# A vision tower on eight cores: fillers without gaps in the front, an epsilon inside the last square, thinner fillers behind layer 0, and other places and owners for the weight splits of layer 0

## The chip, the cores and the metric

One Trainium2 chip, all 8 cores. Each core computes one image of the batch of 8 by itself with the same program and the same weights; nothing passes between cores. The metric is the device time of one execution, in microseconds, of the slowest core. The kernel before takes 191.89 us (median of 3 runs, 191.62 to 193.89).

## The reference, cut to what matters

```
h  = patches(x) @ W + b + pos                    # 64 tokens of 192, two class tokens ahead: S = 66, D = 192
h  = h + complex_attention(layernorm(h))         # 12 heads of 16: scores = |q k*|, softmax, context
x  = layernorm(h);  bias = relative_position_bias
for i in range(4):                               # layers; 1 and 3 have experts
    nx = rmsnorm(x, ln1[i])                      # 12 heads of 64: q, k, v are 192 -> 768
    x  = x + softmax(q k^T + bias) v @ attn_o[i]
    nx = rmsnorm(x, ln2[i])
    y  = relu(nx @ ffn_wi[i]) @ ffn_wo[i]
    if i in (1, 3):                              # all experts are computed, the two largest gates count
        y = y + sum over 8 experts e of cw[:, e] * (gelu(nx @ w1[e]) @ w2[e])
    x = x + y
out = h + rmsnorm(x, ln_f)                       # rmsnorm(x, w) = w * x * rsqrt(mean(x*x) + 1e-6)
```

All of it is float32.

## The kernel before, in words

The program is written in five instruction streams, one per engine, with every wait written by hand (`wait_ge` on a semaphore); each engine works its stream strictly in order. There are 66 rows on the partitions for row work and 128 for transposed work, one tile of rows for the whole image.

**Weights.** Every weight matrix of the layers is a packed tile of 128 x 1152 f32 (576 KB) that SyncE loads in a fixed order, `WEIGHTS`. For the matmuls a weight w is used as two parts, high and low, which together carry its float32 value: ScalarE writes the high part (a copy into fp32r, `high_parts`, L757 to L766), and VectorE or GpSimd subtracts it from the original (`low_parts`, L274 to L283, the subtraction is L281). All weights but the four `attn_o` are split and are numbered by their place in `SPLITS`: 0 and 1 are q and k of layer 0 (first and second halves of the heads), 2 is its v, 3 and 4 its FFN; 5, 6, 7 are q, k, v of layer 1, 8 to 25 its FFN and experts; 26 to 30 are layer 2; 31 on is layer 3. Here "split 6" means weight 6 of that list. `LOW_BY_POOL` says which low parts are GpSimd's. Raw weights wait in 8 slots, split ones in 10; the load of split m waits for the low part of split m - 8 (L324), and SyncE's queue takes loads strictly in turn. Splits 6 and 7 are loaded into the memory of the patch weights and of the complex attention's weights.

**How far each engine splits at which place** is written in tables. ScalarE's are `HIGHS[layer]`, five marks: before k is scaled, between the halves of k, after the context, before the FFN's activation, after it. GpSimd's are `POOL_LOWS[layer]`, three: after the first norm's root, after the inverse sums of the softmax are ready (`diag_ready`), after the second norm's root. VectorE's are `DVE_LOWS[layer]`, one mark, after the second norm's root; and within the expert blocks both go on by `ahead(layer, e)`, VectorE at the end of block e, GpSimd from the moment the expert weights are known (`cw_ready`, L400).

**Front.** TensorE embeds the patches (L481 to L492), VectorE centres the rows, TensorE multiplies by the complex weights (L501 to L507), and squares, magnitudes, softmax and context follow (L516 to L549, L798 to L811, L987 to L1010). Beside it the position bias is made: a small product (L484) is copied by VectorE (`bias_columns`, L909), stored to DRAM by SyncE and read back in another shape (L332 to L335). SyncE stores it after the third weight is issued and waits for the store before it issues the load back and every later weight. GpSimd splits the bias into two parts (L375 to L377). The square root of a norm is GpSimd's too, in two instructions, an add of epsilon and a power (`inverse_root`, L348).

**Fillers.** `warmth(n, bank)` (L419) is n products of a tile of zeros (128 x 512, bf16) into a bank that nobody reads. They stand at fixed places of TensorE's stream, between waits, and run whether or not the data behind them has come.

**Layers.** A layer begins with two transposes of the rows (`x_transposes`); ScalarE takes the first 128 columns (`x_main`, L749), VectorE the rest (`x_tail`); q and k come in two halves, and between them ScalarE scales k, copies transposed tiles and splits weights. In layer 0 VectorE also scales h, which the residual needs later, ahead of the first q (L1018). The expert blocks run as `turn(e)` (transposes of the hidden rows), `w1` of block e + 2, `w2` of block e - 1; `turn(e)` waits until VectorE has taken the low part of the hidden rows of block e - 1 (L689).

## Time and profile before

| | us |
|---|---|
| median of 3 runs | 191.89 |
| profiled execution | 192.59 |
| its span (slowest core, core 0) | 191.0 |
| spans of the 8 cores | 186.5 to 191.0 |
| TensorE busy | 174.4 (91%) |
| GpSimd busy | 121.4 (64%) |
| ScalarE busy | 116.3 (61%) |
| VectorE busy | 107.5 (56%) |
| loaded from DRAM | 35.01 MB |

The span runs from the first to the last instruction of a core; the profiled execution's time lies 1.6 us above its longest span. Busy time counts instructions that work, not waits, and a busy TensorE includes the fillers. Engines are named PE (TensorE), PEld (its weight loads), DVE (VectorE), ACT (ScalarE), POOL (GpSimd) and SP (SyncE); Lnnn is a line of the kernel; times inside a trace are from the start of that core's span.

### The profile page before, as it was taken

The page shows a single profiled execution, that of the slowest core. Times are in us where ns is not written, and L with a number is a line of the kernel's source. Part 1 is how long each engine was busy: PE and PEld are TensorE (multiplying, and loading weights), DVE is VectorE, ACT ScalarE, POOL GpSimd, SP SyncE. Part 2 cuts the span into 40 slices and gives each one's busy share as a digit, 9 for nine tenths or more (in the row PEclk, how much of TensorE's full clock was granted, in tenths as well). Part 3 has the DMA queues.
Part 4 walks back from the last instruction along what each step waited for, and adds up shares of the span by engine and source line. Part 5 has one row for each costly group of instructions (what it writes and reads, how often), then busy time and mean ns, then how long its engine had stood idle before and what let it go on. Part 6 is the DMA issues. An engine that isn't in the chain of part 4 may idle for free.

```text
span 191.0 us, 4662 instructions; the slowest of 8 cores (186.5 to 191.0 us)
## 1 busy us (share of the span) xinstructions
PE 174.4 (91%) x1489; PEld 120.9 (63%) x1489; DVE 107.5 (56%) x256; ACT 116.3 (61%) x190; POOL 121.4 (64%) x84
## 2 busy tenths in 40 slices
PE   5895997799989989999999999898999999999990
PEld 1532563476656766677788967665576668778890
DVE  0134973236333273889999723632327389999562
ACT  3017975456767666599765746676567469993200
POOL 5010135950899955079999949599895408999601
PEclk9999696589999999999999999999999999999999
DMA  4993999993176574308999997635846330820000
GB/s 102 247 293 111 202 299 329 320 362 140 20 225 179 197 219 145 137 5 236 282 291 331 338 353 254 219 109 196 233 153 237 127 125 10 258 106 3 0 3 11
DMA packets 9979, 35.36 MB, mean 185 GB/s; under 512 B 1973, under 2 KB 2595, under 8 KB 9957
## 3 DMA queue, kind: packets, MB, share of 16 engines
q1 hardware_dynamic: 9957, 35.07, 59.0%
q8 instruction: 13, 0.21, 0.4%
q14 instruction: 9, 0.07, 0.1%
HBM read 35.01 MB, written 0.06 MB: 184 GB/s over the span
## 4 chain that ended last, share of the span: by engine, by line
PE 65%; DMA 12%; issue 5%; POOL 5%; SPq 4%; DVE 3%; ACT 3%; POOLq 0%; ACTq 0%; DVEq 0%
PE big L410 46%; PE sc L410 10%; PE tp L473 7%; DMA tokw<-weights 7%; DMA bias_rows<-bias_cols 5%; POOL split L281 4%; SPq L329 2%; ACT v_tok L747 1%; DVE rc L928 1%; DVE inv_diag L1030 1%; SPq L307 1%; ACT hid L858 1%; POOL rstd L350 1%; PE tp L468 0%; PE tp L410 0%
## 5 line engine op out<-in xcount | busy, mean ns | idle before, releaser
L281 POOL TENSOR_TENSOR split<-raw,split 128x1152 fp32r<-128x1152 f32 x27 | 81.2, 3032 | 10.2 <-DVE cw L947 6.0
L744 ACT ACTIVATE split<-raw 128x1152 fp32r<-128x1152 f32 x40 | 45.1, 1162 | 5.4 <-DMA raw<-weights 5.4
L410 PE MATMUL big<-split,xT_hi 128*66 128x384 f32 (+1 forms) x192 | 36.6, 364 | 2.7 <-ACT xT_hi L747 2.7
L281 DVE TENSOR_TENSOR split<-raw,split 128x1152 fp32r<-128x1152 f32 x13 | 26.2, 2024 | 2.2 <-POOL rstd L350 1.0
L410 PEld LDWEIGHTS big<-split,xT_hi 128*66 128x66 f32 (+1 forms) x192 | 16.6, 140 | 16.9 <-issue 14.2
L410 PE MATMUL big<-split,hidT_hi 128*66 128x192 f32 x240 | 25.4, 255 | 0.8 <-ACT hidT_hi L744 0.8
L410 PEld LDWEIGHTS big<-split,hidT_hi 128*66 128x66 f32 x240 | 21.7, 137 | 5.0 <-issue 4.8
L281 POOL TENSOR_TENSOR split<-wc_sb,split 128x1152 fp32r<-128x1152 f32 x6 | 18.2, 3032 | 8.1 <-DVE cw L947 6.1
L410 PE MATMUL big<-split,xT_lo 128*66 128x384 f32 (+1 forms) x96 | 21.3, 347 | 0.0
L410 PE MATMUL big<-warm 128*128 128x512 bf16 x56 | 18.5, 461 | 1.7 <-POOL warm L352 1.7
L858 ACT ACTIVATE hid<-big,rstd 66x384 f32<-66x384 f32 x20 | 10.7, 577 | 11.1 <-PE big L410 8.7
L410 PE MATMUL big<-split,hidT_lo 128*66 128x192 f32 x120 | 14.0, 252 | 0.0
L1064 DVE CAST hidT_hi<-tp 128x198 fp32r<-128x198 f32 x36 | 11.3, 355 | 4.3 <-PE tp L473 3.9
L924 DVE TENSOR_TENSOR hidT_lo<-tp,hidT_hi 128x198 fp32r<-128x198 f32 x40 | 12.5, 353 | 2.0 <-ACT hidT_hi L744 2.0
L1022 DVE TENSOR_SCALAR q_tok<-big,rstd 66x384 f32<-66x384 f32 x8 | 4.9, 613 | 15.1 <-PE big L410 15.1
L281 POOL TENSOR_TENSOR split<-tokw,split 128x1152 fp32r<-128x1152 f32 x3 | 8.0, 2651 | 7.5 <-DVE inv_diag L1030 7.5
L473 PE MATMUL tp<-ident,hid 66*128 66x66 f32 x120 | 11.3, 228 | 0.8 <-ACT hid L858 0.8
L349 POOL TENSOR_SCALAR rstd<-ms 66x1 f32<-66x1 f32 x9 | 1.9, 215 | 15.6 <-ACT sq L778 15.3
L410 PEld LDWEIGHTS big<-split,hidT_lo 128*66 128x66 f32 x120 | 11.7, 137 | 0.0
L410 PE MATMUL sc<-split,xT_hi 128*66 128x384 f32 (+1 forms) x64 | 11.7, 352 | 0.0
L473 PEld LDWEIGHTS tp<-ident,hid 66*128 66x128 f32 x120 | 9.6, 142 | 3.1 <-issue 2.9
L410 PEld LDWEIGHTS big<-split,xT_lo 128*66 128x66 f32 (+1 forms) x96 | 9.6, 140 | 2.6
(157 smaller groups left out, 272.4 us busy)
## 6 DMA issues: line engine op xcount, KB each, us to landing
raw<-weights SPq DMA_DIRECT2D x40, 576.0 KB, 5.8
tokw<-weights SPq DMA_DIRECT2D x6, 576.0 KB, 4.3
wc_sb<-weights SPq DMA_DIRECT2D x6, 576.0 KB, 4.9
o_raw<-weights SPq DMA_DIRECT2D x4, 576.0 KB, 9.0
wc_sb<-wcomplex SPq DMA_DIRECT2D x1, 768.0 KB, 7.0
tokw<-tok_w SPq DMA_DIRECT2D x3, 192.0 KB, 4.5
bias<-bias_rows SPq DMA_DIRECT2D x1, 204.2 KB
patch_sb<-patches SPq DMA_DIRECT2D x1, 198.0 KB, 2.7
```

The source lines that it names most:

```text
L281: engine.tensor_tensor(w[:, 1, :], raw[m % RAW_SLOTS][:, 0:SLOT], w[:, 0, :].bitcast(F32), ALU.subtract).then_inc(lo_ready[parity], 1)
L307: sp.dma_start(tokw_sb[:, ks, :], tok_w[:, ks, :]).then_inc(in_tok[part], 16)
L329: sp.dma_start(raw[m % RAW_SLOTS][:, 0:SLOT], weights[at]).then_inc(w_loaded[m % RAW_SLOTS], 16)
L350: return nc.gpsimd.tensor_tensor(dst, dst, exponent[:, :], ALU.pow)
L410: return nc.tensor.matmul(out_ap, lhsT, rhs, start=first, stop=last, **kw)
L473: last = nc.tensor.transpose(bank_ap[:, n * S:(n + 1) * S], src[:, j * 128:(j + 1) * 128], ident[0:S, 0:S])
L744: return nc.scalar.activation(dst, src, ACT.Copy)
L747: return nc.scalar.activation(dst, src, ACT.Identity, scale=scalar)
L858: nc.scalar.activation(hid[n % 2][:, b * HALF:(b + 1) * HALF], hid_banks(e)[b][0:S, 0:HALF], ACT.Gelu if e else ACT.Relu, scale=rstd[:, k: ...
L924: return nc.vector.tensor_tensor(dst, whole, hi.bitcast(F32), ALU.subtract)
L1022: nc.vector.tensor_scalar(tok["q"][:, half * HALF:(half + 1) * HALF], big[2 * half][0:S, 0:HALF], rstd[:, k:k + 1], None, ALU.mult).then_i ...
L1064: nc.vector.tensor_copy(hi[:, part_of[part], :], tiles(tp[part])).then_inc(hTd_ready, 1)
```

## The change

- **Start.** The tile of zeros is written by VectorE, no longer by GpSimd. TensorE starts with 12 fillers in a row (before: 6, the small bias product, 2 more); the bias product moves behind the patches' products, and its copy moves from VectorE to ScalarE.
- **Front fillers.** Two more ahead of the transposes of q; 26 between the scores and the first transposes of the probabilities, in seven lots (before 16 in six); 2 (before 1) ahead of the context; in layer 0 7 and 2 (before 4 and 1) behind the bias products.
- **Splits.** In the front ScalarE makes the high parts of split 0, then 1, then 2 to 5 ahead of layer 0's rows (before: 0 and 1, then 2, then 3 to 6). VectorE makes the low parts of 0, then 1, and that of 2 now behind the roots, ahead of q (before all three in the front). Splits 6 and 13 pass from GpSimd to VectorE: 6 behind layer 0's second root, 13 behind layer 1's, and so 14 goes into the first expert block. GpSimd makes 3, 4 ahead of the softmax's sums, 5 behind them, 7 and 8 behind the second root (before 3 to 5; 6, 7; 8, 9), waits there until split 6's low part is done, and has one less of them at each mark of layer 1. ScalarE's marks in layers 1 and 3 move by one the same way, and one mark of layer 2.
- **Bias.** GpSimd makes its high part once the second subtraction of the row maxima is done; its low part passes to VectorE.
- **Scaling of h** in layer 0 passes from VectorE to ScalarE, right behind `x_main`.
- **Thinner fillers.** 3 to 1 and 2 to 1 around the transposes, 3 to 2 before the dense FFN's transposes, in layers 1 to 3; 4 to 2 at the head of layer 2.
- **End.** GpSimd writes sqrt(D * epsilon) into a spare column of h, ScalarE squares 193 columns instead of 192, so that the mean square holds epsilon, and the root is one power instead of an add and a power.

```diff
-LOW_BY_POOL = {m for m in range(len(SPLITS)) if 3 <= m < 14 or 27 < m < 40 or m % 2 and m > 14}
-POOL_LOWS = ((6, 8, 10), (13, 14, 14), (32, 34, 36), (39, 40, 40))
-DVE_LOWS = (3, 15, 28, 41)
-HIGHS = ((8, 9, 11, 12, 14), (15, 16, 18, 18), (32, 33, 35, 36, 38), (39, 40, 42, 42))
+LOW_BY_POOL = {m for m in range(len(SPLITS)) if 3 <= m < 13 and m != 6 or 27 < m < 40 or m % 2 and m > 14}
+POOL_LOWS = ((5, 6, 9), (12, 13, 13), (32, 34, 36), (39, 40, 40))
+DVE_LOWS = (7, 14, 28, 41)
+HIGHS = ((8, 9, 11, 12, 13), (14, 15, 17, 18), (32, 33, 35, 36, 37), (38, 39, 41, 42))
...
             pool.wait_ge(bias_loaded, 16)
-            done(nc.gpsimd.tensor_copy(bias_split[:, 0], bias[:, :]))
-            pool.wait_ge(pT_ready, 2)
-            nc.gpsimd.tensor_tensor(bias_split[:, 1], bias[:, :], bias_split[:, 0].bitcast(F32), ALU.subtract).then_inc(bias_ready, 1)
+            pool.wait_ge(sub_ready, 2)
+            nc.gpsimd.tensor_copy(bias_split[:, 0], bias[:, :]).then_inc(bias_hi_ready, 1)
...
+                        if layer == 0:
+                            pool.wait_ge(*low_done(6))
                         split_at = low_parts(nc.gpsimd, pool, 1, split_at, POOL_LOWS[layer][2])
...
             k = NORMS - 1
+            pool.wait_ge(xt_full, 2 * k)
+            nc.gpsimd.memset(h_pad[:, D:D + 1], float(D * EPS_RMS) ** 0.5).then_inc(eps_ready, 1)
             pool.wait_ge(ms_ready, k - 1)
-            inverse_root(rstd[:, k:k + 1], ms[:, k:k + 1], EPS_RMS).then_inc(rstd_ready, 1)
+            nc.gpsimd.tensor_tensor(rstd[:, k:k + 1], ms[:, k:k + 1], exponent[:, :], ALU.pow).then_inc(rstd_ready, 1)
...
             pe.wait_ge(warm_ready, 1)
-            warmth(6, big[0])
-            pe.wait_ge(in_bias, 16)
-            mm(tp[1][0:H, 0:BIAS_COLS], rel_sb[:, :], oneh_sb[:, :], True, True).then_inc(bias_full, 1)
-            warmth(2, big[0])
+            warmth(12, big[0])
...
+            pe.wait_ge(in_bias, 16)
+            mm(tp[1][0:H, 0:BIAS_COLS], rel_sb[:, :], oneh_sb[:, :], True, True).then_inc(bias_full, 1)
             warmth(6, big[0])
...
+            warmth(2, sc[0])
             pe.wait_ge(qa_ready, 1)
...
             pe.wait_ge(v_ready, 1)
-            warmth(5, big[3])
+            warmth(6, big[3])
+            pe.wait_ge(csq_ready, 2)
+            warmth(4, big[3])
             pe.wait_ge(csq_ready, 4)
             warmth(3, big[3])
             pe.wait_ge(mag_ready, 2)
             warmth(3, big[3])
             pe.wait_ge(root_ready, 2)
+            warmth(4, big[3])
+            pe.wait_ge(sub_ready, 1)
+            warmth(4, big[3])
+            pe.wait_ge(sub_ready, 2)
             warmth(2, big[3])
-            pe.wait_ge(sub_ready, 1)
-            warmth(2, big[3])
-            pe.wait_ge(sub_ready, 2)
-            warmth(1, big[3])
...
-                    warmth(4, big[0])
+                    warmth(7, big[0])
                     pe.wait_ge(cvar_ready, 2)
-                    warmth(1, big[0])
+                    warmth(2, big[0])
                 else:
-                    warmth(4 if layer - 1 in MOE_LAYERS else 2, big[0])
+                    warmth(2, big[0])
                 x_transposes(k, h_pad)
-                warmth(2, big[0])
+                warmth(1 if layer else 2, big[0])
...
-            split_at = high_parts(split_at, 7)
+            split_at = high_parts(split_at, 6)
 
             for layer in range(LAYERS):
                 k = ln_no(layer, 1)
                 x_main(k)
                 if layer:
                     mean_square(k)
+                else:
+                    act.wait_ge(rstd_ready, 2)
+                    act.wait_ge(xt_full, 4)
+                    scaled(h[:, :], h[:, :], rstd_ln[:, 1:2]).then_inc(h_scaled, 1)
...
-            mean_square(NORMS - 1)
+            act.wait_ge(eps_ready, 1)
+            act.wait_ge(*residual_done(NORMS - 1))
+            nc.scalar.activation(sq_eps[:, :], h_pad[:, 0:D + 1], ACT.Square, scale=float(D) ** -0.5,
+                                 accum_out=ms[:, NORMS - 1:NORMS]).then_inc(ms_ready, 1)
...
-            split_at = low_parts(nc.vector, dve, 0, split_at, 3)
+            split_at = low_parts(nc.vector, dve, 0, split_at, 2)
+            dve.wait_ge(bias_hi_ready, 1)
+            nc.vector.tensor_tensor(bias_split[:, 1], bias[:, :], bias_split[:, 0].bitcast(F32), ALU.subtract).then_inc(bias_ready, 1)
...
                 x_tail(k)
+                dve.wait_ge(rstd_ready, k + 2)
                 if layer == 0:
-                    dve.wait_ge(rstd_ready, 2)
-                    done(nc.vector.tensor_scalar(h[:, :], h[:, :], rstd_ln[:, 1:2], None, ALU.mult))
-                dve.wait_ge(rstd_ready, k + 2)
+                    split_at = low_parts(nc.vector, dve, 0, split_at, 3)
```

## Rows read from the trace of the kernel before

**Rows 1.** Cores view: microseconds from first to last instruction, mean granted clock.

```profile
core 0: 191.0 us, clock 0.962
core 7: 190.9 us, clock 0.980
```

**Rows 2.** Chain of work that ended last, core 0: start us, us, what.

```profile
6.89 10.38 DMA bias_rows<-bias_cols
```

**Rows 3.** Timeline, ScalarE of core 7: start us, us, operation, [idle before <-releaser].

```profile
32.32 1.17 ACT L744 ACTIVATE split<-raw 128x1152 fp32r<-128x1152 f32 x1 [1.28 <-DMA raw<-weights]
...
34.89 0.30 ACT L747 ACTIVATE xT_hi<-tp,feat_sb 128x66 fp32r<-128x66 f32 x1
...
37.86 0.58 ACT L747 ACTIVATE k_tok<-big,rstd 66x384 f32<-66x384 f32 x1 [0.78 <-PE big L410]
...
41.42 0.57 ACT L747 ACTIVATE k_tok<-big,rstd 66x384 f32<-66x384 f32 x1
...
51.66 0.32 ACT L747 ACTIVATE xT_hi<-tp,feat_sb 128x66 fp32r<-128x66 f32 x1 [0.78 <-PE tp L466]
```

**Rows 4.** SyncE's issue of splits 8 and 9, and split 8's time to landing, core 7.

```profile
22.91 1.40 SPq L329 DMA_DIRECT2D raw<-weights  x2
...
raw<-weights SPq DMA_DIRECT2D x1, 576.0 KB, 16.3
```

**Rows 5.** The same of core 0, and its second scaling of k.

```profile
22.73 1.30 SPq L329 DMA_DIRECT2D raw<-weights  x2
...
raw<-weights SPq DMA_DIRECT2D x1, 576.0 KB, 15.1
...
41.63 0.57 ACT L747 ACTIVATE k_tok<-big,rstd 66x384 f32<-66x384 f32 x1
```

**Rows 6.** Windows, core 7: us, busy PE, PEld, DVE, ACT, POOL; granted clock, DMA.

```profile
36.50:39.90 3.40, 3.40 (x18) 2.42 (x18) 0.72 (x2) 1.17 (x2) 3.40 (x2) 0.50 0.99 391
```

**Rows 7.** Timeline of GpSimd, core 7, layer 0: low parts of splits 3, 4 and 5.

```profile
33.84 7.88 POOL L281 TENSOR_TENSOR split<-raw,split 128x1152 fp32r<-128x1152 f32 x3
```

**Rows 8.** Timeline of VectorE, GpSimd, TensorE, core 0, layer 1's FFN and experts.

```profile
76.63 1.36 DVE L281 TENSOR_TENSOR split<-tokw,split 128x1152 fp32r<-128x1152 f32 x1 [1.01 <-POOL rstd L350]
...
82.49 0.64 DVE L1064 CAST hidT_hi<-tp 128x198 fp32r<-128x198 f32 x2 [0.17 <-DVE cw L947]
...
87.95 2.23 DVE L281 TENSOR_TENSOR split<-raw,split 128x1152 fp32r<-128x1152 f32 x1 [0.17 <-ACT split L744]
...
82.52 2.69 POOL L281 TENSOR_TENSOR split<-wc_sb,split 128x1152 fp32r<-128x1152 f32 x1 [6.06 <-DVE cw L947]
85.16 11.30 POOL L281 TENSOR_TENSOR split<-raw,split 128x1152 fp32r<-128x1152 f32 x3
...
85.56 0.54 PE L473 MATMUL tp<-ident,hid 66*128 66x66 f32 x6
```

**Rows 9.** Timeline of VectorE and TensorE, core 0, end of layer 1's experts.

```profile
105.29 0.64 DVE L1064 CAST hidT_hi<-tp 128x198 fp32r<-128x198 f32 x2
...
106.81 0.54 PE L473 MATMUL tp<-ident,hid 66*128 66x66 f32 x6
```

**Rows 10.** Timeline of GpSimd, core 0, layer 0's second root.

```profile
53.72 0.22 POOL L349 TENSOR_SCALAR rstd<-ms 66x1 f32<-66x1 f32 x1
```

**Rows 11.** Timeline of GpSimd and VectorE, core 0, layer 1's attention.

```profile
60.95 7.87 POOL L281 TENSOR_TENSOR split<-raw,split 128x1152 fp32r<-128x1152 f32 x3
...
68.62 0.62 DVE L1030 TENSOR_TENSOR inv_diag<-ident,rc 66x396 f32<-66x396 f32 x1
```

**Rows 12.** Timeline of TensorE, core 0: fillers at the start and ahead of layer 2.

```profile
1.73 2.72 PE L410 MATMUL big<-warm 128*128 128x512 bf16 x6 [1.73 <-POOL warm L352]
...
111.02 1.04 PE L410 MATMUL big<-warm 128*128 128x512 bf16 x4
```

**Rows 13.** Timeline of GpSimd, core 0, the last root.

```profile
187.64 0.21 POOL L349 TENSOR_SCALAR rstd<-ms 66x1 f32<-66x1 f32 x1 [7.93 <-ACT sq L778]
188.00 0.56 POOL L350 TENSOR_TENSOR rstd<-rstd,exponent 66x1 f32<-66x1 f32 x1
```

More of the change, by code:

```diff
@@ L152, in vit_tower @@
         xT_hi, xT_lo = sb("xT_hi", [128, 2, S], F32R), sb("xT_lo", [128, 2, S], F32R)
-        sq = sb("sq", [S, D])
+        sq, sq_eps = sb("sq", [S, D]), sb("sq_eps", [S, D + 1])
         stats, mv = sb("stats", [S, 2, 6]), sb("mv", [S, 2, 2])
@@ L195, in vit_tower @@
         hi_ready, lo_ready = sem("hi_ready"), [sem("lo_by_dve"), sem("lo_by_pool")]
+        bias_hi_ready, h_scaled = sem("bias_hi_ready"), sem("h_scaled")
+        eps_ready = sem("eps_ready")
         gate_hi_ready, gate_lo_ready = sem("gate_hi_ready"), sem("gate_lo_ready")
@@ L350, in inverse_root @@
                 return nc.gpsimd.tensor_tensor(dst, dst, exponent[:, :], ALU.pow)
-            nc.gpsimd.memset(warm[:, :], 0.0).then_inc(warm_ready, 1)
             nc.gpsimd.memset(exponent[:, :], -0.5)
@@ L541, in _ @@
                 probs_T(g)
-            warmth(1, big[3])
+            warmth(2, big[3])
             for g in range(2):
@@ L660, in _ @@
                 k = ln_no(layer, 2)
-                warmth(3, sc[1])
+                warmth(1 if layer else 3, sc[1])
                 x_transposes(k, h_pad)
-                warmth(2, sc[1])
+                warmth(1 if layer else 2, sc[1])
                 def dense_rows_out():
@@ L668, in dense_rows_out @@
                     firsts, seconds = range(KT // 2), range(KT // 2, KT)
-                    warmth(3, sc[0])
+                    warmth(2 if layer else 3, sc[0])
                     pe.wait_ge(hid_a_ready, hid_a_count(layer, 0))
@@ L783, in _ @@
             table_of(ACT.Sqrt)
+            act.wait_ge(bias_full, 1)
+            copy(bias_cols[:, :], tp[1][0:H, 0:BIAS_COLS]).then_inc(bias_cols_ready, 1)
             x_main(0)
@@ L786, in _ @@
             copy(gate_split[:, 0], gate[:, :, :, :]).then_inc(gate_hi_ready, 1)
-            split_at = high_parts(0, 2)
+            split_at = high_parts(0, 1)
             act.wait_ge(rstd_ready, 1)
@@ L796, in _ @@
             scaled(tok["v"][:, 0:D], big[3][0:S, 0:D], rstd_ln[:, 0:1]).then_inc(v_ready, 1)
-            split_at = high_parts(split_at, 3)
+            split_at = high_parts(split_at, 2)
             for g, where in enumerate((sc[0], sc[1], big[0], big[1])):
@@ L966, in add_block @@
                 dve.wait_ge(acc_done, n + 1)
-            bias_columns()
+            nc.vector.memset(warm[:, :], 0.0).then_inc(warm_ready, 1)
             dve.wait_ge(in_rows, 16)
@@ L985, in _ @@
             nc.vector.tensor_copy(kT2[:, :, 0, :], tp[1][:, 0:CT * S].rearrange("p (j n) -> p j n", j=CT)).then_inc(kTd_ready, 1)
-            split_at = low_parts(nc.vector, dve, 0, 0, 2)
+            split_at = low_parts(nc.vector, dve, 0, 0, 1)
             for g in range(4):
@@ L1038, in _ @@
                 dve.wait_ge(o_full, layer + 1)
+                dve.wait_ge(h_scaled, 1)
                 rows_for(ln_no(layer, 2), h_pad, o_added, lambda out, cols, twice: nc.vector.tensor_tensor(
```

3 lines of the change are left out of this document (removed).

## The prediction, before the changed kernel ran

> **What bounds the kernel now.** I read the cores first. They run 186.5 to 191.0 us, and the latest two end together [rows 1], so what counts is the slowest core's own delay. From the second scaling of k in layer 0 to the end it takes 191.0 - 41.63 = 149.4 us on core 0 and 190.9 - 41.42 = 149.5 on core 7 [rows 1, 3, 5]: behind that point the cores are alike, ahead of it they differ.
>
> There, the chain of waits begins with the loads. SyncE issues the store of the bias at 6.89 and it is through 10.38 us later, because it stands behind the big loads in one queue [rows 2]; only then go out the load back and all further weights. The timeline of ScalarE shows what waits for them: on core 7 the high part of split 5 starts at 32.32 on the landing of its load, split 6 follows, and only then are the rows taken, at 34.89 [rows 3]. k is scaled at 37.86 and 41.42, and the second norm's rows follow at 51.66 [rows 3]. Between the two scalings ScalarE makes the high part of split 8. Its load was issued at 22.91 and took 16.3 us, so it landed at 39.2 [rows 4]; on core 0 at 22.73 + 15.1 = 37.8 [rows 5]. The windows show why core 7 needs 3.56 us between the scalings: from 36.5 to 39.9 TensorE is busy all the time at a granted clock of 0.50, the lower of its two levels, 1.2 GHz [rows 6].
>
> **The front: first landing, then clock.** The change lets ScalarE take the rows ahead of split 6, so at 32.32 + 1.17 = 33.5 on core 7, 1.4 us sooner [rows 3]. Splits 6 and 7 move behind them, ahead of k, so this alone doesn't bring k. SyncE's order of loads isn't touched. The bias store is issued later, as its product comes behind the patches, but it stands in the same place of the queue and its 10.38 us are a wait for the loads ahead, so it should land as now [rows 2]. Hence split 8 lands at 39.2 on core 7 as before, and the second k can't be scaled ahead of 39.2 + 1.17 = 40.4, 1.0 us sooner than now [rows 3, 4]. On core 0 the bound is 37.8 + 1.2 = 39.0, 2.6 us sooner [rows 5]. What comes ahead (12 fillers at the start, q a copy earlier, the bias's low part on VectorE, h scaled by ScalarE) is hidden behind these landings: it costs nothing, and gains nothing. It would be bare if the rows came later than 33.5.
>
> A new wait stands in VectorE's stream here: the low part of split 2, ahead of q. Alone such a subtraction takes 1.36, beside GpSimd's 2.23 [rows 8]. It starts when the root is done, and so does GpSimd's lot of splits 3 and 4, which begins at 33.84 now [rows 7]. By 2.23, q starts at 36.1, hidden. The rows show more, though: GpSimd's three take 11.30, or 3.77 each, so one ends at 85.16 + 3.77 = 88.93; VectorE's, issued at 87.95, ends at 90.18, 1.25 behind that [rows 8]. So it waited out GpSimd's whole instruction and then ran. In layer 0 GpSimd's takes 7.88 / 3 = 2.63 [rows 7], and q would start at 33.84 + 2.63 + 1.36 = 37.8, as now. The Trainium skill says the same in SBUF — State Buffer, section Who interferes with whom: of a GpSimd instruction that reads SBUF and a VectorE one with two SBUF inputs, the one issued first holds the shared ports to its end, and the other is blocked. By that rule the front's gain on core 7 would be only what the clock gives; by the plain 2.23 it is 1.0. I take 1.0: the root itself should come earlier, since one copy of 1.17 [rows 3] less stands ahead of q in the front. The bounds are 0 and 1.0 on core 7, 2.6 on core 0.
>
> **Layer 0's FFN and layer 1's attention.** GpSimd makes two low parts behind the sums now, and its add for the second root starts at 53.72 behind them [rows 10]; with one, it is ready 2.63 sooner than that, and the mean square decides. But split 6 now stands on VectorE behind the root, 1.36 [rows 8], ahead of the second half of the hidden rows, and GpSimd waits for it before 7 and 8. So the gain of at most 1 us is eaten on VectorE, and GpSimd's lot of three in layer 1, which ends at 60.95 + 7.87 = 68.82, comes about 0.5 later. VectorE's product for the inverse sums stands at 68.62, 0.62 long, right at that end [rows 11]; it has two inputs in SBUF and would wait for the lot. From -0.3 to +0.5; I take +0.2.
>
> **The experts of layer 1.** Split 14 moves into VectorE's first block, one subtraction more: 1.36, and GpSimd starts that much later if VectorE is first. GpSimd works there without a gap (11.30 for three), so it hardly catches up, and VectorE waits for it in every block [rows 8]. At the end, VectorE takes block 7's hidden rows at 105.29; that, 0.64, and the low parts, about as long, leave 0.3 to TensorE's next transposes at 106.81, which wait for them [rows 9]. So 0 to 1.36 - 0.3 = 1.1; I take 0.4, since the transposes come in pairs only at this end.
>
> **The rest.** A filler takes 0.26 at the upper clock (four in 1.04) and 0.45 at the start (six in 2.72) [rows 12]. Two fewer at the head of layer 2 give 2 x 0.26 = 0.5 at most, and nothing if the rows come late; I take 0.2. Elsewhere the thinner fillers are costed at nothing: they lie beside VectorE's rows; without that cover each would be worth 0.26. The last root loses its add: 188.00 less 187.64, 0.36 [rows 13]; one more column squared is nothing. The marks moved in layers 2 and 3 put copies where ScalarE waits: 0. SyncE's queue is moved past too: the loads of splits 13, 14 and 22 wait for the low parts of 5, 6 and 14, which come later, the last by 82.49 - 76.63 = 5.9 and its own 1.36 [rows 8], and every later load stands behind them. But the eight raw slots hold four blocks of two splits, at GpSimd's pace of 3.77 a block some 15 us; so this is hidden, and what isn't would show as ScalarE waiting for a load.
>
> **The sum** on core 7: -1.0 + 0.2 + 0.4 - 0.2 - 0.36 = -0.96, so 189.9. Core 0 gets to 188.5, so core 7 becomes the last, and the slowest core gains 191.0 - 189.9 = 1.1. The profiled execution took 192.59, 0.70 above the median; from it this gives 191.5, and from the median, which counts, **190.8 us**.
>
> **Rivals.**
> - *The front gives nothing on the latest core* (0.18): split 2 waits out GpSimd's instruction, q comes at 37.8 and the low clock falls on the same stretch. For it: rows 7 and 8. Against it: GpSimd makes two low parts there, not three. Without the 1.0 the time is 191.8.
> - *Core 7's late landing is an accident* (0.24): elsewhere 37.8 is the latest, the gain is core 0's 2.6, and the experts hide split 14: -2.6 + 0.2 - 0.2 - 0.36 = -3.0, 188.9; with layer 0's FFN at its good end, 188.4. Against it: both late cores stand at the same end now by different causes.
> - *Slower: GpSimd takes the ports first in the experts* (0.11). When the expert weights are known, VectorE's next instruction starts at 82.49 and GpSimd's at 82.52, 0.03 apart [rows 8]. If GpSimd holds the ports, split 14 waits to 85.21, ends at 86.5, and with the hidden rows behind it, 1.2, TensorE's transposes of 85.56 start 2.1 later. 190.8 - 0.4 + 2.1 = 192.5. It decides as soon as those 0.03 turn.
> - *Slower by more: fillers at the low clock* (0.05). 39 fillers stand ahead of layer 0's rows instead of 24, in order and unconditional. At 0.45 for 0.26 each costs 0.19; the landing hides some 1 us and the gain another 1.1, so from the eleventh slow one on it is a loss; all 39 give 191.9 + 28 x 0.19 = 197.2.
>
> **The numbers.** The forecast has 0.42, with a range of its own from 190.0 to 191.6. To hold 8 in 10 the range goes from 188.4 (the second rival's good end) to 192.7 (the third). A change below 2%, 188.05 to 195.7, can't be told from none here. Faster than that is a part of the second rival and of what I have not seen: 0.12. Slower is the fourth: 0.04. Within: 0.84.
>
> **What would show it.** The front: core 7's second k right behind split 8's copy, and TensorE's granted clock at 1.00 between 30 and 40. Split 2: its duration beside GpSimd, near 1.4, 2.2 or 4. Layer 1: the product for the inverse sums longer than 0.62. The experts: split 14 ahead of GpSimd's first, and a gap ahead of the last transposes. The end: no add. I would be wrong if the loads themselves land at other times, or if some layer behind the first loses its clock.

## The result: slower, 197.3 us, because one core loses its clock in layer 0

The changed kernel takes 197.33 us (median; 196.79 to 198.04) beside 192.5 us for the kernel before in the same comparison. The ratio is 1.026, with a 95% interval from 1.020 to 1.033. The forecast was 190.8 us, with a range up to 192.7. Here and below a median is over all executions of a kernel, while a ratio leaves out those that lie over 1.5% above the kernel's fastest or in which one half of the chip is slower than the other.

The profiled execution took 196.79 us. Its cores view, four of the eight cores (microseconds, mean granted clock):

```profile
core 0: 195.2 us, clock 0.952
core 1: 192.3 us, clock 0.979
...
core 5: 193.1 us, clock 0.968
...
core 7: 189.6 us, clock 0.991
```

Core 7, for which the forecast's sum was made, is 1.25 us faster than before [rows 1]. Core 0 is 4.2 us slower, and has the lowest clock. In the four further executions the last core was core 1 (196.5 us), core 7 (195.6), core 2 (195.4) and core 5 (195.9), each time with a mean clock of 0.952. So it is no property of one core: in each of these five executions some core falls far behind, and the slowest sets the time.

The timeline of core 0 in layer 0 shows where this begins (start us, us, engine, operation, in brackets the idle time before and what ended it):

```profile
32.57 6.35 POOL L283 TENSOR_TENSOR split<-raw,split 128x1152 fp32r<-128x1152 f32 x2
...
32.79 3.65 DVE L283 TENSOR_TENSOR split<-raw,split 128x1152 fp32r<-128x1152 f32 x1 [1.17 <-POOL rstd L384]
36.36 0.60 DVE L1034 TENSOR_SCALAR q_tok<-big,rstd 66x384 f32<-66x384 f32 x1
...
32.99 0.92 PE L414 MATMUL big<-split,xT_hi 128*66 128x384 f32 x4
37.11 0.56 PE L477 MATMUL tp<-ident,q_tok 66*128 66x66 f32 x3 [3.19 <-DVE q_tok L1034]
...
39.93 0.58 ACT L753 ACTIVATE k_tok<-big,rstd 66x384 f32<-66x384 f32 x1 [0.28 <-PE big L414]
...
55.30 0.32 ACT L753 ACTIVATE xT_hi<-tp,feat_sb 128x66 fp32r<-128x66 f32 x1 [2.33 <-PE tp L470]
```

Read it from the top. GpSimd starts split 3 at 32.57, VectorE its low part of split 2 at 32.79, 0.22 later. VectorE's takes 3.65 us instead of 1.36 [rows 8]: GpSimd's first subtraction is over at 35.22, and VectorE's ends 1.22 behind that. Only then comes q, at 36.36. TensorE, whose products for q had long been done, idles 3.19 us ahead of q's transposes. From the second k to the second norm's rows it is then 55.30 - 39.93 = 15.37 us, where it was 51.86 - 41.63 = 10.23.

The windows of core 0, and below it the same stretch of core 7 (us from:to, length, busy PE, PEld, DVE, ACT, POOL with instructions, granted clock, DMA share, GB/s):

```profile
27.00:36.30 9.30, 5.78 (x32) 2.65 (x30) 6.66 (x12) 5.96 (x8) 5.86 (x8) 1.00 1.01 329
36.40:53.40 17.00, 16.29 (x116) 12.11 (x117) 5.57 (x13) 8.33 (x14) 5.14 (x2) 0.50 0.41 132
...
36.60:53.40 16.80, 15.62 (x147) 10.10 (x145) 8.15 (x20) 10.61 (x21) 6.15 (x4) 1.00 0.52 175
```

Up to 36.3 core 0's TensorE has the upper clock and is busy 5.78 of 9.30 us; from 36.4 to 53.4 it has the lower one (0.50, 1.2 GHz) and is busy nearly throughout, with 116 instructions where core 7 at 1.00 gets through 147. The kernel before had its low stretches ahead of 40, the last of them on six cores at 28 to 33, on cores 0 and 7 up to 40 [rows 6]; here they reach into layer 0's attention, where TensorE is busy nearly throughout and the work simply takes longer. All cores at once, from the two traces (us):

| core | rows taken, before / after | second k, before / after | second k to second norm's rows, before / after | end, before / after |
|---|---|---|---|---|
| 0 | 34.20 / 30.73 | 41.63 / 39.93 | 10.23 / 15.37 | 191.0 / 195.2 |
| 1 | 32.69 / 31.08 | 38.14 / 40.28 | 10.08 / 10.56 | 187.5 / 192.3 |
| 2 | 32.82 / 30.27 | 39.17 / 39.77 | 10.24 / 11.39 | 188.6 / 191.0 |
| 3 | 33.90 / 32.59 | 39.23 / 39.81 | 10.24 / 11.24 | 188.6 / 190.9 |
| 4 | 32.90 / 30.86 | 39.50 / 39.42 | 10.25 / 11.26 | 188.9 / 190.6 |
| 5 | 33.32 / 31.50 | 39.25 / 39.00 | 10.24 / 14.18 | 188.7 / 193.1 |
| 6 | 31.86 / 30.15 | 37.20 / 39.61 | 10.22 / 11.42 | 186.5 / 190.8 |
| 7 | 34.89 / 32.29 | 41.42 / 39.60 | 10.24 / 10.15 | 190.9 / 189.6 |

The rows come 1.3 to 3.5 us sooner on every core. The second k levels out between 39.0 and 40.3, since on every core it stands behind q's transposes, and so behind split 2: cores 0 and 7 gain 1.7 and 1.8 us, cores 1 and 6 lose 2.1 and 2.4. Then seven of eight cores pay for the clock: 0.5 to 1.2 us on five, 3.9 and 5.1 on two. TensorE's idle time ahead of q's transposes is 3.2 to 3.5 us on cores 0, 1, 2, 4 and 6, 1.9 to 2.1 on cores 3 and 5, and 0.54 on core 7, the one core without a low stretch behind it. Core 7 had its low stretch sooner, from 33.2 to 36.6 behind 1.44 us of idle time ahead of its rows' products; at that clock they took so long that little of the wait for q was left.

Behind layer 0's attention a smaller loss stands on every core. Core 7, timeline of layer 1:

```profile
58.93 0.22 POOL L351 TENSOR_SCALAR rstd<-ms 66x1 f32<-66x1 f32 x1
...
59.83 7.87 POOL L283 TENSOR_TENSOR split<-raw,split 128x1152 fp32r<-128x1152 f32 x3
...
60.80 0.37 PE L477 MATMUL tp<-ident,q_tok 66*128 66x66 f32 x3 [0.37 <-DVE q_tok L1034]
...
66.95 1.17 DVE L1042 TENSOR_TENSOR inv_diag<-ident,rc 66x396 f32<-66x396 f32 x1
...
68.27 0.56 PE L414 MATMUL sc<-inv_diag,ones 66*64 66x198 f32 x4 [0.39 <-DVE inv_diag L1042]
...
81.06 1.36 DVE L283 TENSOR_TENSOR split<-tokw,split 128x1152 fp32r<-128x1152 f32 x1 [0.17 <-DVE cw L958]
82.33 0.63 DVE L1077 CAST hidT_hi<-tp 128x198 fp32r<-128x198 f32 x2
...
106.28 0.56 PE L477 MATMUL tp<-ident,hid 66*128 66x66 f32 x6 [0.81 <-DVE hidT_lo L935]
```

GpSimd's add for layer 1's first root stands at 58.93, straight behind its low part of split 8, so q comes late and TensorE idles 0.37. VectorE's product for the inverse sums takes 1.17 where it took 0.62 [rows 11], since GpSimd's lot of three, from 59.83, ends only at 67.7; TensorE idles 0.39. Between the rows of layer 1's two norms lie 16.09 us instead of 15.51. In the experts the added split 14 stands at 81.06 ahead of the hidden rows, and its 1.36 come out as 0.81 idle us of TensorE ahead of the last transposes: 37.97 us to layer 2's rows instead of 37.45. At the end, 40.35 us instead of 40.58.

### The profile page after: what moved, and what is told of

Same layout as the page of the kernel before. It is cut to its first block, busy times and chain, and to the rows that moved or that the text cites. A ratio compares the mean times of both kernels' runs of the same rounds, so it can differ in the third digit from the quotient of the medians.

```text
span 195.2 us, 4681 instructions; the slowest of 8 cores (189.6 to 195.2 us)
## 1 busy us (share of the span) xinstructions
PE 177.2 (91%) x1495; PEld 123.2 (63%) x1495; DVE 113.7 (58%) x258; ACT 117.4 (60%) x192; POOL 117.0 (60%) x80
## 4 chain that ended last, share of the span: by engine, by line
PE 64%; issue 10%; DVE 9%; POOL 8%; ACT 3%; DMA 3%; SPq 1%; POOLq 0%; DVEq 0%; ACTq 0%
PE big L414 44%; PE sc L414 11%; PE tp L477 7%; POOL split L283 4%; DMA rows_sb<-rows 3%; DVE rc L939 1%; POOL rstd L352 1%; DVE inv_diag L1042 1%; POOL bias_split L377 1%; PE tp L482 1%; DVE split L283 1%; ACT v_tok L753 1%; DVE mag L1001 1%; SPq L309 1%; DVE q_tok L1034 1%
## 5 line engine op out<-in xcount | busy, mean ns | idle before, releaser
L283 POOL TENSOR_TENSOR split<-raw,split 128x1152 fp32r<-128x1152 f32 x26 | 79.8, 3087 | 20.0 <-DVE inv_diag L1042 14.0
L750 ACT ACTIVATE split<-raw 128x1152 fp32r<-128x1152 f32 x40 | 45.6, 1162 | 5.1 <-DMA raw<-weights 5.1
L414 PE MATMUL big<-split,xT_hi 128*66 128x384 f32 (+1 forms) x192 | 36.3, 364 | 1.2 <-ACT xT_hi L753 0.7
L283 DVE TENSOR_TENSOR split<-raw,split 128x1152 fp32r<-128x1152 f32 x14 | 30.0, 2143 | 4.6 <-POOL rstd L352 2.2
L283 POOL TENSOR_TENSOR split<-wc_sb,split 128x1152 fp32r<-128x1152 f32 x6 | 19.4, 3234 | 11.9 <-DVE cw L958 6.1
L414 PEld LDWEIGHTS big<-split,xT_hi 128*66 128x66 f32 (+1 forms) x192 | 16.5, 140 | 14.0 <-issue 11.6
L414 PE MATMUL big<-warm 128*128 128x512 bf16 x70 | 19.5, 411 | 2.8 <-DVE warm L980 1.9
L414 PE MATMUL big<-split,xT_lo 128*66 128x384 f32 (+1 forms) x96 | 21.8, 355 | 0.0
L414 PEld LDWEIGHTS big<-warm 128*128 128x128 bf16 x70 | 6.7, 107 | 10.2 <-issue 6.0
L1034 DVE TENSOR_SCALAR q_tok<-big,rstd 66x384 f32<-66x384 f32 x8 | 4.9, 613 | 13.5 <-PE big L414 11.6
L414 PEld LDWEIGHTS big<-split,hidT_lo 128*66 128x66 f32 x120 | 11.6, 137 | 0.0
L750 ACT ACTIVATE qkT<-tp 128x396 f32<-128x396 f32 (+1 forms) x9 | 4.4, 484 | 9.4 <-PE tp L477 9.4
```

Source lines behind the costliest of these rows:

```text
L283: engine.tensor_tensor(w[:, 1, :], raw[m % RAW_SLOTS][:, 0:SLOT], w[:, 0, :].bitcast(F32), ALU.subtract).then_inc(lo_ready[parity], 1)
L414: return nc.tensor.matmul(out_ap, lhsT, rhs, start=first, stop=last, **kw)
L750: return nc.scalar.activation(dst, src, ACT.Copy)
L1034: nc.vector.tensor_scalar(tok["q"][:, half * HALF:(half + 1) * HALF], big[2 * half][0:S, 0:HALF], rstd[:, k:k + 1], None, ALU.mult).then_i ...
```

## The experiments

**Theory A:** q's wait leaves TensorE idle, the granted clock falls behind the idle time, and the uncovered work of layer 0 pays. **Rival B:** something else, the longer run of fillers above all, lets the clock fall whatever q does. **Rival C:** q's wait itself is the price. Ratios are to the kernel before, in the same comparison.

### GpSimd second

```diff
             split_at = 0
+            pool.wait_ge(*low_done(2))
             for layer in range(LAYERS):
```

> GpSimd waits for VectorE's low part of split 2 before it starts splits 3 and 4; the rest is the changed kernel. Theory A (split 2 waits out GpSimd's first subtraction, TensorE idles some 3.2 us ahead of q's transposes, and the granted clock falls behind that idle time): split 2 takes about 1.4 us instead of 3.65, the idle time ahead of q's transposes is under 1.3 us on every core, and from the second scaling of k to the second norm's rows it is again 10.2 to 10.3 us on nearly every core (10.15 to 15.4 in the changed kernel). The slowest core ends near 190, the time is 190 to 192. Rival B (the longer run of fillers in the front, or something else ahead of layer 0, makes the clock fall whatever q does): the idle time is gone and the clock still falls; the stretch stays at 11 us on most cores and 14 to 15 on the worst, the time is 195 to 198. Rival C (q's wait itself is the price and the clock is a bystander): the stretch keeps its length, and k's second scaling comes 2 us sooner: 194 to 196.

194.87 us, ratio 1.013 (1.005 to 1.020). Split 2 now takes 1.36 us on every core, and the stretch from the second k to the second norm's rows is 10.1 to 10.2 us on seven cores. Core 3 is the eighth; its timeline and its window:

```profile
32.52 1.16 ACT L751 ACTIVATE split<-raw 128x1152 fp32r<-128x1152 f32 x1 [0.45 <-DMA raw<-weights]
33.59 0.30 ACT L754 ACTIVATE xT_hi<-tp,feat_sb 128x66 fp32r<-128x66 f32 x1
...
34.03 0.88 PE L415 MATMUL big<-split,xT_hi 128*66 128x384 f32 x4 [2.23 <-ACT xT_hi L754]
...
34.40 1.35 DVE L283 TENSOR_TENSOR split<-raw,split 128x1152 fp32r<-128x1152 f32 x1
```

```profile
35.50:45.70 10.20, 10.04 (x66) 7.28 (x63) 2.42 (x5) 4.93 (x8) 5.23 (x2) 0.50 0.87 302
```

So the order of the two subtractions was the cause of q's long wait. Behind the second k the clock holds on seven cores, which neither B nor C had expected. A second cause of the same kind shows: ScalarE's copy of split 5 waits for its load ahead of the rows, TensorE idles 2.23 us, and the clock falls behind that. Core 7 (2.51 us idle) shows it too. Two cores have a low stretch of 3.4 us at 70 in layer 1, 1.6 us each. I had expected 190 to 192; these cores are why it was not, and in the other three executions it is core 6, 7 or 6 that ends last, at 192.7 to 195.2. Idle time alone is no sure sign: cores 2, 4 and 6 idle 1.2 us ahead of q's transposes and keep the upper clock.

### The wait filled

```diff
                 rows_main(k, big[2:4], seconds)
+                if layer == 0:
+                    warmth(12, tp[1])
```

> The changed kernel with 12 fillers of TensorE in layer 0 between the first products with split 1 and the transposes of q, where TensorE waits for q; q is as late as in the changed kernel. Theory A: the idle time ahead of q's transposes is filled, split 2 still takes about 3.7 us, and the clock holds: from the second k to the second norm's rows 10.2 to 10.5 us on nearly every core, the time 190.5 to 193. Rival B: the clock falls all the same, 195 to 198. Rival C: nothing changes, 196.5 to 198.5, since q still comes late.

195.04 us, ratio 1.010 (1.006 to 1.015). Core 0, timeline and window:

```profile
33.85 2.76 PE L414 MATMUL tp<-warm 128*128 128x512 bf16 x12
37.25 0.37 PE L477 MATMUL tp<-ident,q_tok 66*128 66x66 f32 x3 [0.63 <-DVE q_tok L1036]
...
39.36 0.57 ACT L755 ACTIVATE k_tok<-big,rstd 66x384 f32<-66x384 f32 x1
...
49.51 0.32 ACT L755 ACTIVATE xT_hi<-tp,feat_sb 128x66 fp32r<-128x66 f32 x1 [0.85 <-PE tp L470]
```

```profile
36.40:53.40 17.00, 15.44 (x145) 10.10 (x145) 8.34 (x20) 10.64 (x20) 6.14 (x5) 1.00 0.47 153
```

This is the cleanest separation. Split 2 still takes 3.64 us on core 0 and q still comes at 36.5, but from 36.4 to 53.4 the granted clock is 1.00 and the stretch is 10.15 us; on all eight cores it is 10.13 to 10.16. The fillers do nothing but keep TensorE busy, so the idle time, not the wait itself, brings the clock down here: C alone can't be, and B falls, since the long run of fillers in the front is unchanged. The time by itself would not tell them apart: it misses A's 190.5 to 193 and lies at the edge of B's range. It gains only 1.6%, some 3 us, by the ratios of two comparisons, because two cores, idle 1.85 and 1.91 us ahead of their late rows, fall to the low clock ahead of these fillers (on core 1 they take 3.54 us), get their second k at 42.6 and end at 192.9 and 192.8, and because the loss of 1.2 us behind layer 0 stays on all.

### Split 2 moved in the kernel before

```diff
-            split_at = low_parts(nc.vector, dve, 0, split_at, 3)
+            split_at = low_parts(nc.vector, dve, 0, split_at, 2)
...
                 dve.wait_ge(rstd_ready, k + 2)
+                if layer == 0:
+                    split_at = low_parts(nc.vector, dve, 0, split_at, 3)
```

> The kernel before with one part of the change alone: VectorE makes the low part of split 2 behind the first layer's root, ahead of q, instead of in the front. Theory A: split 2 takes 3 to 4 us beside GpSimd, TensorE idles 2 us or more ahead of q's transposes on every core, the clock is low behind it, and the time rises by 2 to 6 us over the kernel before, to 194.5 to 198.5. Rival B (the fillers of the front are what matters): q comes later by 1 to 2 us but the clock behind it is as before, and the time rises by 0 to 2 us.

199.2 us, ratio 1.035 (1.028 to 1.042): this one move, in the old kernel with the old fillers, costs at least as much as the whole change. Core 5, the slowest of the profile at 196.7:

```profile
32.65 7.82 POOL L281 TENSOR_TENSOR split<-raw,split 128x1152 fp32r<-128x1152 f32 x3
...
38.22 3.46 DVE L281 TENSOR_TENSOR split<-raw,split 128x1152 fp32r<-128x1152 f32 x1 [0.24 <-DVE h_pad L1018]
...
42.36 0.56 PE L473 MATMUL tp<-ident,q_tok 66*128 66x66 f32 x3 [2.74 <-DVE q_tok L1024]
```

VectorE waits here behind GpSimd's third instruction, which ends at about 40.5, and takes 3.46; the second k comes at 45.2, and the next stretch takes 12.4 us. On this core the clock is low from 33.2 to 50.2 already; it falls within 3.82 us of idle time ahead of the products of its late rows, so the run shows the price of the move and not of q's wait alone. What the rest of the change does beside it, 1.026 against 1.035, is a gain rather than a loss, if anything; the two intervals overlap.

### Owners back

The first of these edits, and of the change's tables the owners and lots of before (6 and 13 with GpSimd, no wait for 6).

> GpSimd second as in the first of these runs, and the owners and lots of the split weights as in the kernel before (GpSimd takes 6 and 13 again, no wait for 6); fillers, front and epsilon as in the changed kernel. Theory A for the rest of the loss (the lots, not the thinner fillers): from layer 1's first rows to its second 15.3 to 15.5 us instead of 16.1, from there through the experts to layer 2's rows 37.4 to 37.5 instead of 37.95, so 1.1 to 1.2 us less than the first run: 189 to 191. Rival (the thinner fillers cost these): both stretches stay at 16.1 and 37.95, and the time is that of the first run.

193.95 us (189.66 to 194.51), too scattered for a ratio. The stretches answer the question better: 15.5 us between layer 1's two norms on all eight cores (with the change 16.1) and 37.3 to layer 2's rows (37.95). Every run below with the old owners has 15.4 to 15.6 and 37.3 to 37.5, with thin fillers and with thick ones; those with the new owners keep 16.1 and 38.0. So the lots cost the 1.2 us, not the thinner fillers. In layer 0 five cores need 11.6 to 15.4 us behind the second k; four of them idle 1.2 to 1.7 us ahead of its transposes, where ScalarE's copy of split 8 waits for its load.

### Split 2 between the two scalings of q

```diff
-                if layer == 0:
-                    split_at = low_parts(nc.vector, dve, 0, split_at, 3)
                 for half in range(2):
                     dve.wait_ge(proj_full["q"], 2 * layer + half + 1)
...
+                    if layer == 0 and half == 0:
+                        split_at = low_parts(nc.vector, dve, 0, split_at, 3)
```

> The changed kernel with one line moved: VectorE makes the low part of split 2 between the two scalings of q, not ahead of them; GpSimd starts when it did. Theory A (TensorE's idle time ahead of q's transposes brings the low clock): that idle time is under 0.7 us on cores whose rows come early, q is scaled 2 us sooner, and the granted clock stays at 1.00 through layer 0 on them, so 10.2 us from the second k to the second norm's rows. With the late landing of split 5 left as it is, the cores that idle 1.5 us or more ahead of the rows still fall to the low clock, and the time is 192 to 195. Rival B (the clock falls whatever q does): 196 to 198, with 11 us or more on most cores.

195.05 us, with a scatter from 191.82 to 198.77 that gives no verdict. In the profile no core idles ahead of the first q's transposes any more, and cores 2, 3, 4 and 6 keep 1.00 through layer 0. Cores 0 and 7 idle 1.8 and 2.2 us ahead of the rows and core 5 1.7; cores 1 and 5 idle 1.2 ahead of the second k's transposes. Of these core 1 pays most, 10.2 us at 0.50 and 193.1 us in all. What is left are ScalarE's waits for the loads of split 5, ahead of the rows on all cores (0.2 to 0.9 us), and of split 8, ahead of the second k on seven (0.4 to 1.1).

### No load on the path

The edit before this one, the owners of before, and:

```diff
-            split_at = high_parts(split_at, 6)
+            split_at = high_parts(split_at, 5)
...
-HIGHS = ((8, 9, 11, 12, 13), ...
+HIGHS = ((7, 8, 10, 11, 13), ...
```

> Split 2 between the scalings of q; owners and lots of the split weights as in the kernel before; and on ScalarE the high part of split 5 behind the rows, of split 7 behind the first scaling of k, and of split 8 behind the context, so that no copy that waits for a load stands ahead of the rows or of either k. Front, fillers and epsilon as in the changed kernel. Theory A with the landings as second cause: no idle time of TensorE over 1 us between 30 and 45, second scaling of k at 36.5 to 38, clock 1.00 through layer 0 on nearly every core, 15.5 us in layer 1's attention and 37.4 in its experts: every core ends between 185 and 188.5, the time is 187 to 190. Rival (the loads were hidden anyway, or another load takes their place): k's second scaling stays at 39 or later, 190 to 194.

190.26 us, ratio 0.985 (0.979 to 0.992). The rows stand at 30.8 to 31.3 on all cores, where e.g. core 7 of the changed kernel had 32.3, and the second k at 36.3 to 37.9: 2.0 to 3.9 us sooner than in the changed kernel. Five cores end at 186.0 to 186.3; cores 1, 4 and 6, at 187.1 to 188.4, still have a low stretch in layer 0, from 43.6 to 50.4 on core 6. So the copies of splits 5 and 8 did hold up the rows and the second k once q no longer did. How much of it was waiting for the loads, and how much the copies' own 1.16 us each, the run doesn't separate. In the changed kernel itself the copy of split 8 waits for its load on no core: it stands behind the tiles that TensorE transposes once q is there. And the late low stretches are not behind a long gap: on core 6 TensorE is busy 4.89 of the 5.60 us from 38.0 to 43.6, where the clock falls, and its longest gap there is 0.59.

### The front's fillers as before

> The kernel of the run before this one with the fillers of the front as in the kernel before (24 ahead of layer 0's rows instead of 39). If the unbroken fillers are what keeps the clock up (theory D): low stretches in the front again, as in the kernel before at 19 to 23 and at 28 to 33, the rows 0.5 to 2 us later, and the time 1 to 3 us above the run before this one. If they are idle decoration: the same time within 0.5 us. If they cost, as my fourth rival had it: 0.5 to 2 us below.

188.69 us, ratio 0.978 (0.971 to 0.985). In the profile all eight cores end within 1.6 us of one another; one of the four executions took 193.65, with core 5 alone far behind at 191.9. Three of the cores, and core 0's windows:

```profile
core 0: 186.1 us, clock 0.991
core 1: 186.6 us, clock 0.988
core 2: 185.0 us, clock 0.989
```

```profile
29.90:33.30 3.40, 3.34 (x11) 1.93 (x11) 1.18 (x5) 2.38 (x4) 2.54 (x7) 0.50 1.02 340
33.40:60.00 26.60, 24.95 (x227) 16.65 (x229) 12.14 (x28) 17.77 (x32) 23.97 (x13) 1.00 0.67 210
```

Each core idles 2.2 to 2.5 us at 27 to 30 and has one low stretch of 3.4 us behind it, on the rows' first products, and none in the rest of layer 0. The rows come when they came with the unbroken fillers (29.7 to 31.2), and the second k too (36.3 to 38.1): the clock holds up to 29.8 in either, and the low stretch behind it costs the second k nothing. So the added fillers buy nothing there. (They are 21: the counts of 39 and 24 begin at the scores, and six more stand ahead of them.)

### Thick fillers behind layer 0

> The second of these runs with the fillers behind layer 0 as thick as in the kernel before. If the thinner ones only save time: 0.3 to 1 us above the second run, the stretches of layers 1 to 3 longer by what the fillers take. If they let the clock fall in layer 1's attention (one or two cores showed a low stretch at 70 to 75 in the changed kernel and with GpSimd second): no such stretch here, and the slowest core of some executions 1 to 2 us sooner, so 0 to 1 us below.

189.89 us, ratio 0.985 (0.979 to 0.991): no difference to the kernel with thin ones that can be told; layer 1's experts take 37.4 instead of 37.3. Neither shows a low stretch behind layer 0. The few at 70 to 75 that other runs show (core 1 of the changed kernel at 71.7, cores 0 and 5 with GpSimd second, core 3 in the next run) all stand in kernels with the new owners, but rare as they are this is not a proof of their cause.

### The changed kernel with the old front fillers

> The changed kernel with one part undone: the fillers of the front are the 24 of the kernel before instead of 39. Split 2 still stands ahead of q and waits out GpSimd's subtraction. Theory A (the wait and the idle time behind it make the loss, wherever the front's clock was): TensorE idles 2 us or more ahead of q's transposes, and the time stays at 195 to 199. Theory F (the unbroken fillers make the loss: where the front kept the upper clock throughout, the low level comes later, in layer 0; with the old fillers it comes at 28 to 33, where it is covered): a low stretch near 30 on nearly every core, none or few behind 36, and the time 191 to 194.

195.98 us, ratio 1.013 (1.006 to 1.020), beside 1.026 (1.020 to 1.033) with the unbroken ones. The time is A's, which had 195 to 199, and not F's, which had 191 to 194. (Theory F, in the expectation, is rival B in a sharper form: a front that never fell has its low stretch later.) But the clock is half F's: each core has a low stretch that begins between 24 and 33, as F had it, and q's transposes then find only three cores idle for 2 us or more, where A had expected that idle time throughout. Four cores have a second low stretch from 38 on. So A's wait stays, and the fillers have a share: 1.4%, some 2.6 us, by the middles of two intervals that just touch. In the kernel with no load on the path it was 0.7% (0.985 and 0.978), again with intervals that overlap. Core 0 of it, at 193.4 us the last:

```profile
36.47 0.38 PE L477 MATMUL tp<-ident,q_tok 66*128 66x66 f32 x3 [2.83 <-DVE q_tok L1031]
```

Behind these 2.83 us the clock is low from 38.1 to 51.8, though it had been low from 24.5 to 31.3 already. On this core an early low stretch did not protect from a later one.

### The kernel before with no load on the path

```diff
-            split_at = high_parts(split_at, 7)
+            split_at = high_parts(split_at, 5)
...
-HIGHS = ((8, 9, 11, 12, 14), ...
+HIGHS = ((7, 8, 10, 11, 14), ...
```

> The kernel before with one edit that the change does not have: ScalarE makes the high parts of splits 5 and 6 behind the rows, of 7 behind the first k and of 8 behind the context, so that no copy that waits for a load stands ahead of the rows or of k. If the landings of splits 5 and 8 are what bounds the front (as the prediction had it): rows at 30.5 to 32 on every core, k's second scaling at 36.5 to 39, the late cores 2 to 4 us sooner, time 188 to 190.5. If they are hidden behind something else: 191.5 to 193.5.

191.4 us, ratio 0.988 (0.984 to 0.993). In the profile seven cores end at 187.5 to 188.1; core 2, low from 28.1 to 35.0, at 191.1. Moving four copies (splits 5 to 8) was worth 1.2% in the old kernel. The expected 188 to 190.5 was missed, and not by that one execution: in the other four the last core ends at 189.3 to 189.9. The rows come at 32.0 to 34.6, not 30.5 to 32, for ScalarE now waits 0.3 to 3.4 us for TensorE's transposes. So the loads were one bound of the front, and TensorE stood close behind them.

### The second wait filled

The kernel with no load on the path, with 4 fillers ahead of the second q's transposes.

> The kernel with no load on the path (unbroken fillers in the front, 190.3 when it ran) with 4 fillers of TensorE in layer 0 ahead of the transposes of the second q, where five of its cores idled 0.75 to 0.84 us. Theory A (idle time brings the low level): the late low stretches at 43 to 50 that three cores showed are gone or rarer, every core near 186, the time 188 to 189.5. Theory F (with a front that never fell, the low level comes in layer 0 whatever fills the gap): one to three cores still show one, 189.5 to 191.5.

189.78 us, ratio 0.982 (0.977 to 0.987), which can't be told from 0.985 without them. In the profile the late low stretches are gone; core 0 alone has one, from 36.4 to 39.8, behind 1.43 us of idle time ahead of k's transposes. The time is in the range that F had (189.5 to 191.5), just above A's, and one core with a low stretch is what F allowed too. So it does not settle the two.

### The fastest once more

> The fastest kernel so far once more, in more rounds (no load on the path, split 2 between the scalings of q, the owners and the front's fillers of the kernel before, and of the change the order of the front, the thinner fillers behind layer 0 and the epsilon). If the first result holds: 188 to 189.5, a ratio of 0.975 to 0.985 to the kernel before, all cores within 2 us of one another, with one low stretch near 30 each. If it was a lucky set of executions: 190 to 192.

Ratio 0.978 (0.973 to 0.982), the same as the first time, and 189.63 us median. It beats both kernels. The tail is not gone: in one of the six executions core 1 ends at 195.7 with a mean clock of 0.943, and the time is 197.46.

## Why the prediction was wrong, by its own steps

**The sum came near for the core it was made for, in part by luck.** On core 7 the forecast was -0.96 us. Measured: -1.82 up to the second k, -0.09 to the second norm's rows, +0.65 through layer 0's FFN and layer 1's attention, +0.52 in the experts, -0.51 behind them; together -1.25. The largest term came by another road than the sum's, as told below. What failed for the time is the step from this core to the slowest.

**"Behind that point the cores are alike."** This was read in the kernel before, where 149.4 and 149.5 us lie behind the second k, and was carried over to the changed one. There it is 195.2 - 39.93 = 155.3 on core 0 and 150.0 on core 7. The premise held only because no core had a low stretch behind 40. The sum had no term for what an idle TensorE does to the work after it. Measured, the stretch behind the second k grew by 5.1 us on core 0 and 3.9 on core 5, and it is back at 10.15 us on every core when the idle time is filled.

**Split 2 on VectorE.** The rows gave two values, 2.23 us plain, or GpSimd's whole instruction and 1.25 behind its end. I took the first, and with it a hidden cost. Measured 3.62 to 3.68 on all eight cores, with q at 36.36 on core 0; the second value gives 32.57 + 2.65 + 1.25 = 36.47. The Trainium skill's rule in SBUF — State Buffer, section Who interferes with whom, that the shared ports are an exclusive lock, agrees with this: 3.65 beside GpSimd, 1.36 when GpSimd came second. It spoke against the change, and the rows bore it out. The first rival had this mechanism, at 191.8; it let the low clock fall on the same stretch as before, beside the wait, and not on the work behind it.

**The front, "first landing, then clock", costed at nothing.** The second k was to wait for the landing of split 8. Core 7, before and changed:

```profile
39.97 0.50 ACT L744 ACTIVATE qkT<-tp 128x396 f32<-128x396 f32 x1 [1.53 <-PE tp L473]
40.37 1.16 ACT L744 ACTIVATE split<-raw 128x1152 fp32r<-128x1152 f32 x1
```

```profile
36.74 0.60 DVE L1034 TENSOR_SCALAR q_tok<-big,rstd 66x384 f32<-66x384 f32 x1
...
38.15 0.50 ACT L750 ACTIVATE qkT<-tp 128x396 f32<-128x396 f32 x1 [1.34 <-PE tp L477]
38.55 1.16 ACT L750 ACTIVATE split<-raw 128x1152 fp32r<-128x1152 f32 x1
39.60 0.57 ACT L753 ACTIVATE k_tok<-big,rstd 66x384 f32<-66x384 f32 x1
```

In both kernels the copy of split 8 follows straight on the transposed tile, which waited for TensorE; it waits for its load on no core (in the changed kernel it had landed at 38.0 on core 7, not at the 39.2 taken over from before). What came last was q: the root came 0.9 us sooner, q with it, at 36.74 instead of 37.84 though split 2 stood ahead of it, and by then the clock was up again. That is the 1.82, and that it lies near the forecast 1.0 is luck. The wait that was hidden in the sum was the one that set the second k, and on seven cores it was idle time of TensorE with work at the low clock behind it. The Trainium skill says in TensorE: Matmul & The Clock Gate, section HAM oscillation — how this bites in real kernels, that a wait can send TensorE back to the lower clock, so that the work behind it starts there; the trace agrees, with 3.19 us of idle time on core 0 and then 0.50.

**Layer 0's FFN and layer 1's attention, +0.2, at most +0.5.** Measured +0.65. The product for the inverse sums waited as foreseen (1.17). Not foreseen was layer 1's root: in the kernel before its add came 0.2 us after GpSimd was free, now it stands directly behind split 8's low part, and TensorE idles 0.37.

**Experts, +0.4.** Measured +0.52, at the named place: TensorE's gap ahead of the last transposes. In it are the two fewer fillers at the head of layer 2, which the sum had at -0.2; with the old owners they are worth 0.1 (37.3 with them thin, 37.4 thick). The third rival's exchange did not come: VectorE started split 14 at 81.06, GpSimd at 81.09.

**Fillers and end.** The last root without its add, core 0 again:

```profile
192.21 0.54 POOL L409 TENSOR_TENSOR rstd<-ms,exponent 66x1 f32<-66x1 f32 x1 [7.92 <-ACT sq_eps L887]
```

From layer 3's last rows to the end core 7 takes 40.35 us instead of 40.58: 0.23 of the 0.36 [rows 13]. Costed at nothing but worth something: layer 2's FFN takes 7.03 us instead of 7.40. It is not its thinner filler, since with the thick one it takes 7.02 to 7.07 ("Thick fillers behind layer 0"). ScalarE makes one copy there where it made two, by the moved mark of layer 2; no run undoes that mark alone, so that this is the cause is not shown. The fourth rival, slower by fillers at the low clock, had the right sign and an account that didn't come: the front's fillers ran at 1.00 on core 0, so that its 197.2 for 39 slow ones lies beside the measured time by accident. Taking the added ones out gave up to 1.4% back.

**What stays open.** Why the low stretch lasts 3.4 us on one core and 17.1 on another with the same code, and why the unbroken front made the late ones more frequent. For the long waits for q and for late rows the runs show that it goes with idle time of TensorE ahead of it. For other low stretches they don't: on core 0 of the kernel before the clock falls at 29.8, and on core 6 with no load on the path at 43.6, where the gaps just ahead are at most 0.40 and 0.59 us. What picks the core in an execution they don't show either.

## What to carry to other kernels

When a wait is put ahead of an operation that TensorE needs, cost two things: the wait on the chain, and TensorE's idle time with the work behind it at half the clock; the second was the larger on the core that set the time. Where the time is that of the slowest of eight cores, make the sum for every core that could become the last, and don't carry "alike behind this point" from one kernel to the next. And look for copies that stand in an in-order stream ahead of critical work and may wait there for a load: moving four of them was worth 1.2% in the old kernel.

## What the runs showed of the hardware

- A VectorE subtraction of two SBUF tiles that came 0.22 us after GpSimd's took 3.65 us instead of 1.36, and GpSimd's next one, from 35.18, took 3.74 instead of 2.65: here the two took turns, instruction by instruction, and each paid for the other's. The order of two starts 0.2 us apart was worth over 2 us.
- The granted clock stayed at 0.50 for 17.1 us on core 0 while TensorE was busy for 16.29 of 17.00 us. Being busy again did not bring it back soon on that core; on most others the low stretch lasted 3.4 to 6.8 us.
- Twelve fillers, 2.76 us of TensorE's time that wait for nothing and give nothing, made the kernel 1.6% faster (ratio 1.010 instead of 1.026): with them the clock stayed up for the work behind.
